# Reordering VectorE and ScalarE work in the feed-forward groups of a one-layer language-model tower

**Profiler page.** How to read it: one execution, slowest core, us unless ns; L and a number is a source line. 1 busy time by engine, 2 the same in 40 slices (tenths; PEclk the granted TensorE clock), 3 DMA queues, 4 the chain that set the end, 5 groups by cost and what they waited for, 6 DMA issues and landing times. The chain is left out here.

```text
span 1121.7 us, 28488 instructions
## 1 busy us (share of the span) xinstructions
PE 977.6 (87%) x10976; PEld 854.7 (76%) x11008; DVE 748.7 (67%) x1516; ACT 663.6 (59%) x1768; POOL 311.2 (28%) x336
## 2 busy tenths in 40 slices
PE   2987988999989998899998998877889888988987
PEld 1776787798878988889887887765677777767876
DVE  3797855677556775657656576575677686776757
ACT  1465777777566775767767656643445463454534
POOL 6775000021112210221112221270415143250423
PEclk9999979999999999999999999988999898998989
DMA  5497691644446435455364263450535243351423
GB/s 183 119 249 234 202 254 30 138 82 119 110 86 142 97 103 126 87 123 111 87 145 87 67 177 113 77 171 17 152 93 152 61 127 113 90 164 48 147 74 115
DMA packets 105953, 136.62 MB, mean 122 GB/s; under 512 B 11608, under 2 KB 89840, under 8 KB 105712
## 3 DMA queue, kind: packets, MB, share of 16 engines
q0 software_dynamic: 20736, 63.21, 23.7%
q1 hardware_dynamic: 85104, 71.84, 23.1%
HBM read 97.18 MB, written 37.75 MB: 120 GB/s over the span
## 5 line engine op out<-in xcount | busy, mean ns | idle before, releaser
L805 ACT ACTIVATE probs<-ps,neg_max 128x128 f32<-128x128 f32 (+1 forms) x512 | 236.0, 530 | 34.4 <-DVE neg_max L1055 33.1
L1055 DVE TENSOR_REDUCE neg_max<-ps 128x2 f32<-128x512 f32 (+1 forms) x192 | 133.0, 693 | 120.3 <-PE ps L1396 119.4
L659 POOL DMA_INDIRECT leaf_rows<-leaf,leaf_at x128 | 128.3, 1003 | 215.1 <-DVE leaf_at L1195 180.8
L1592 PE MATMUL ps<-wo_hi,m_hi 128*128 128x256 f32 x384 | 120.9, 315 | 16.8 <-DVE m_lo L1181 16.8
L1364 PE MATMUL ps<-q_stack,r_stack 97*128 97x64 bf16 x1536 | 117.6, 234 | 19.3 <-ACT att_b L817 9.1
L908 ACT ACTIVATE acts<-ps,small 128x512 f32<-128x512 f32 x96 | 64.9, 676 | 108.7 <-remote 56.8
L805 ACT ACTIVATION_READ_ACCUMULATOR probs<-ps,neg_max 128x1 f32 x512 | 129.1, 260 | 0.0
L1406 PE MATMUL ps<-ident,probs 128*128 128x128 f32 x768 | 120.4, 280 | 2.1 <-ACT probs L805 2.1
L1364 PEld LDWEIGHTS ps<-q_stack,r_stack 97*128 97x128 bf16 x1536 | 98.6, 112 | 27.6 <-ACT att_b L817 17.3
L1592 PE MATMUL ps<-wo_lo,m_hi 128*128 128x256 f32 x384 | 116.1, 302 | 0.0
L1592 PE MATMUL ps<-wo_hi,m_lo 128*128 128x256 f32 x384 | 115.8, 301 | 0.0
(11 more groups left out here) (135 smaller groups left out, 2131.1 us busy)
## 6 DMA issues: line engine op xcount, KB each, us to landing
qk_d<-parts SPq DMA_DIRECT2D x32, 384.0 KB, 3.5
q_stack<-qk_d SPq DMA_DIRECT2D x48, 256.0 KB, 5.7
k_stack<-qk_d SPq DMA_DIRECT2D x192, 64.0 KB, 2.8
k_stack<-qk_d SPq DMA_DIRECT2D x48, 128.0 KB, 4.7
h_d<-h_new SPq DMA_DIRECT2D x8, 512.0 KB, 3.6
v_d<-v_out SPq DMA_DIRECT2D x8, 512.0 KB, 4.9
v_in<-v_d SPq DMA_DIRECT2D x8, 512.0 KB, 5.8
y_d<-y1s POOLq DMA_DIRECT2D x32, 128.0 KB, 4.0
```

The lines of the kernel that those rows point to most:

```text
L659: pool.indirect_dma_start(leaf_rows[r][:, i, :], None, leaf, off).then_inc(leaf_loaded[r], 16)
L805: ins = nc.scalar.activation(pr[:, cols], sc[:, cols], ACT.Exp, bias=neg_max[:, x:x + 1], accum_out=sums[par][:, x // XB, x % XB:x % XB + 1])
L1055: nc.vector.tensor_reduce(neg_max[:, s * XP[par]:(s + 1) * XP[par]], ps[:, 2 + s % 2, :].rearrange("p (x s) -> p x s", x=XP[par]), AX.X, A ...
L1592: ins = nc.tensor.matmul(ps[:, 6 + i // 2, (i % 2) * C:(i % 2 + 1) * C], a[p % 2][m][:, i * P:(i + 1) * P], b[:, tile(p, m), :], start=(p ...
```

**Old kernel.**

| what | value |
|---|---|
| time, median of 3 runs | 1132.11 us |
| the profiled execution: its time, its span | 1123.55 us, 1121.7 us |
| TensorE matmul busy | 977.6 us (87%) |
| VectorE busy | 748.7 us (67%) |
| ScalarE busy | 663.6 us (59%) |
| GpSimd busy | 311.2 us (28%) |
| combine matmuls, 3 x 384 (L1592) | 120.9 + 116.1 + 115.8 us |
| TensorE idle for a late `m_lo` ahead of them | 16.8 us |
| mean DMA traffic | 122 GB/s |

**Computes.**

```
h = tok_weight[x] + (lora_A[x] @ lora_B) * 8 / sqrt(8)
h = h + attention(layernorm(h))          # scores q.k + q.embk[rel], values v + embv[rel], then @ Wproj + bproj
x = layernorm(h)
logits = x @ W_in.T + b_in               # 8 trees x 255 nodes
acts = silu(logits)
current = root of each tree
for d in range(7):                       # go right where the node's logit is positive
    moves = (logits > 0)[current]
    current = child(current, moves)
    dmap += one_hot(current)
out = h + (acts * dmap) @ W_out.T        # only nodes on the path count
```

**Modification.**

- VectorE, `trees`: `turns` and the decision stand ahead of the previous tree's subtraction in all trees (`low(g, 0)` moves from tree 1 to between `turns` and `decide` of tree 2); `leaf_add` comes after `low`; the norm of the next group is cut in two, its statistics at tree 1 and its rest at tree 3.
- ScalarE, `trees`: `leaf_silu` of tree p runs after the silu of tree p + 3 and not p + 2; the root of the variance after tree 1 and not 2; at the end of a group `copy_x3` stays ahead of `leaf_silu`, but in the first group it comes behind it.
- SyncE: the load of the next h waits for the first leaf of the group before the present one and not for that group's output, and is issued ahead of the store.
- The last attention tail, inside the first group: two PSUM banks (0 and 1) where one was used, no waits between its halves, and its steps at trees 5, 7 and 9.

```diff
-        TAIL_BACK_AT, TAIL_YT_AT, TAIL_PROJ_AT = (4, 5), (6, 7), (8, 8, 9, 9)
+        TAIL_BACK_AT, TAIL_YT_AT, TAIL_PROJ_AT = (5, 5), (7, 7), (9, 9, 9, 9)
...
-        def tail_bank(g):
-
-            return 0 if last(g) else 7
+        def tail_bank(g, n):
+
+            return n if last(g) else 7
...
-                need(sp, out_ready, g - 1)
+                need(sp, leaf_done, LT * (g - 2) + 1)
...
                     load_h(g + 1, 1 - par)
+                    store(g - 1, half, 1 - par)
+
+            def last3(g, half, par):
+                store(g - 1, half, 1 - par)
                 store(g, half, par)
...
                     if first(g) and p in TAIL_YT_AT:
-                        tail_yt(G - 1, TAIL_YT_AT.index(p))
+                        tail_yt(G - 1, 0)
+                        tail_yt(G - 1, 1)
                     silus(g, p)
-                    if p == PAR - 1 and following:
+                    if p == PAR - 1 and following and not first(g):
                         copy_x3(g + 1, 1 - par)
-                    if p - 2 in LEAVES:
-                        leaf_silu(g, p - 2)
-                    if p == 2 and following:
+                    if p - 3 in LEAVES:
+                        leaf_silu(g, p - 3)
+                    if p == PAR - 1 and first(g):
+                        copy_x3(1, 1)
+                    if p == 1 and following:
                         root3(g + 1)
...
+            def norm_stats(g, half, par):
+                dve.wait_ge(h3_loaded[par], 16 * (half + 1))
+                need(dve, xn3_ready, g)
+                layer_norm_stats(dve, g, h3[par], stats3, mv3, ln3, var3, chain3)
+
+            def norm_rest(g, par):
+                layer_norm_rest(dve, g, h3[par], mv3, ln3, None, std3, norm3, chain3)
+
+            def last_tail(p):
+                for a in range(2):
+                    if TAIL_BACK_AT[a] == p:
+                        tail_norm(G - 1, 1, a)
+                for a in range(2):
+                    if TAIL_PROJ_AT[2 * a + 1] == p:
+                        tail_proj(G - 1, a)
+
             def trees(g, half, par, following):
                 for p in range(PAR + 2):
-                    early = p == 3 and following
-                    if p - 1 in LEAVES and not early:
+                    if p - 1 in LEAVES:
                         turns(g, p - 1)
-                    if first(g) and p in TAIL_BACK_AT:
-                        tail_norm(G - 1, 1, TAIL_BACK_AT.index(p))
-                    if first(g) and p in TAIL_PROJ_AT:
-                        tail_proj(G - 1, TAIL_PROJ_AT.index(p) // 2)
-                    if p < PAR and not early:
+                    if p == 2:
+                        low(g, 0)
+                    if p < PAR:
                         decide(g, p)
-                    if p - 1 in LEAVES and not early:
+                    if p - 1 in LEAVES:
                         index(g, p - 1)
-                    if p - 4 in LEAVES:
-                        leaf_add(g, par, p - 4)
-                    if 1 <= p <= PAR and not early:
+                    if first(g):
+                        last_tail(p)
+                    if 2 <= p <= PAR:
                         low(g, p - 1)
                     if p == (9 if first(g) else 8) and following:
                         low_x3(g + 1, 1 - par)
+                    if p == 1 and following:
+                        norm_stats(g + 1, half + par, 1 - par)
+                    if p == 3 and following:
+                        norm_rest(g + 1, 1 - par)
+                    if p - 4 in LEAVES:
+                        leaf_add(g, par, p - 4)
                     if p - 3 in LEAVES:
                         leaf_dots(g, half, par, p - 3)
...
-                    if p == 2 and following:
-
-                        def between():
-                            turns(g, 2)
-                            decide(g, 3)
-                            index(g, 2)
-                            low(g, 2)
-
-                        front3(g + 1, half + par, 1 - par, between)
...
                 if a == 0:
                     pe.wait_ge(y_summed, g + 1)
                     pe.wait_ge(y2_copied, 4 * (g + 1))
-                else:
+                elif not last(g):
                     pe.wait_ge(yn_ready, 2 * g + 1)
...
-                if t == 2:
+                if t == 2 and not last(g):
                     pe.wait_ge(proj_ready, 2 * g + 1)
```

More of the change, by code:

```diff
@@ L199, in layer_norm, with layer_norm_stats @@
         def layer_norm(dve, call, src, st, mvt, lnt, dst, variance, std, done, chain, between=lambda: None):
+            layer_norm_stats(dve, call, src, st, mvt, lnt, variance, chain)
+            between()
+            layer_norm_rest(dve, call, src, mvt, lnt, dst, std, done, chain)
+        def layer_norm_stats(dve, call, src, st, mvt, lnt, variance, chain):
             n = [call * LN_LINKS]
@@ L216, in layer_norm, with layer_norm_rest, link @@
             nc.vector.tensor_scalar(lnt[:, 0, :], mvt[:, :, 1], EPS, None, ALU.add).then_inc(variance, 1)
-            between()
+        def layer_norm_rest(dve, call, src, mvt, lnt, dst, std, done, chain):
+            n = [call * LN_LINKS + 2]
+            def link(ins):
+                n[0] = n[0] + 1
+                ins.then_inc(chain, 1)
+                dve.wait_ge(chain, n[0])
             dve.wait_ge(std, call + 1)
@@ L608, in body3 @@
                     load_h(g + 1, 1 - par)
+                    store(g - 1, half, 1 - par)
+            def last3(g, half, par):
+                store(g - 1, half, 1 - par)
                 store(g, half, par)
-            groups(sp, lambda: None, body3, store)
+            groups(sp, lambda: None, body3, last3)
             for s in out_stored:
@@ L826, in tail_yt @@
                 act.wait_ge(yt_full, 2 * g + m + 1)
-                nc.scalar.activation(yt[:, m, :], ps[:, tail_bank(g), :], ACT.Copy).then_inc(yt_copied, 1)
+                nc.scalar.activation(yt[:, m, :], ps[:, tail_bank(g, m), :], ACT.Copy).then_inc(yt_copied, 1)
             def y1_done(g, half, par, s):
@@ L1086, in tail_norm @@
                         yn[:, b, :].rearrange("p (h d) -> p h d", h=H),
-                        ps[:, tail_bank(g), j * C:(j + 1) * C].rearrange("p (d h) -> p h d", h=H),
+                        ps[:, tail_bank(g, a), j * C:(j + 1) * C].rearrange("p (d h) -> p h d", h=H),
                         sums[par][:, :, b:b + 1].to_broadcast([P, H, HD]), ALU.mult)
@@ L1092, in tail_proj @@
                 dve.wait_ge(proj_full, 2 * g + a + 1)
-                nc.vector.tensor_tensor(yn[:, 2 * a:2 * a + 2, :], ps[:, tail_bank(g), :].rearrange("p (i c) -> p i c", i=2),
+                nc.vector.tensor_tensor(yn[:, 2 * a:2 * a + 2, :], ps[:, tail_bank(g, a), :].rearrange("p (i c) -> p i c", i=2),
                                         bp[:, :].unsqueeze(1).to_broadcast([P, 2, C]), ALU.add).then_inc(proj_ready, 1)
@@ L1458, in tail_back @@
                         t = 2 * a + j
-                        ins = nc.tensor.transpose(ps[:, tail_bank(g), j * C + m * P:j * C + (m + 1) * P], y1c[:, m, t * P:(t + 1) * P], ident[:])
+                        ins = nc.tensor.transpose(ps[:, tail_bank(g, a), j * C + m * P:j * C + (m + 1) * P], y1c[:, m, t * P:(t + 1) * P], ident[:])
                 ins.then_inc(y_back, 1)
@@ L1464, in tail_yt @@
                     pe.wait_ge(yn_ready, 2 * (g + 1))
-                else:
+                elif not last(g):
                     pe.wait_ge(yt_copied, 2 * g + 1)
                 for i in range(TILES):
-                    ins = nc.tensor.transpose(ps[:, tail_bank(g), i * P:(i + 1) * P], yn[:, i, m * P:(m + 1) * P], ident[:])
+                    ins = nc.tensor.transpose(ps[:, tail_bank(g, m), i * P:(i + 1) * P], yn[:, i, m * P:(m + 1) * P], ident[:])
                 ins.then_inc(yt_full, 1)
@@ L1478, in tail_proj @@
                 for m in range(CM):
-                    ins = nc.tensor.matmul(ps[:, tail_bank(g), i * C:(i + 1) * C], yt[:, m, t * P:(t + 1) * P], wp[:, m, :],
+                    ins = nc.tensor.matmul(ps[:, tail_bank(g, t // 2), i * C:(i + 1) * C], yt[:, m, t * P:(t + 1) * P], wp[:, m, :],
                                            start=(m == 0), stop=(m == CM - 1))
```

**After the run.** The kernel now needs 5.1% less time.

The changed kernel took 1072.41 us (median of 4 runs, 1068.85 to 1074.23) against 1130.53 us (median of 4, one run more than above). The ratio is 0.9486, with a 95% interval of 0.9448 to 0.9525: 58 us less, where 34 us had been forecast.

The account below looks back on a forecast made before the run. TensorE was taken to bound the feed-forward groups, so only its idle time and clock could be won. Gains of 40 and 6 us less losses of 4 and 8 gave 34 us, hence 1098 us, range 1080 to 1124.

Parts of the forecast that it names:

- TensorE bounds these groups, and its pauses are what can be won: Eight feed-forward groups: TensorE busy 42.03 of 48.0 us in a middle one; some 4.5 of 5.2 us waits come back.
- The cause of the late m_lo, "ScalarE's leaf silu stands ahead of the last tree's silu": Middle group: TensorE waits 2.4 us for the last m_lo, as ScalarE's leaf silu waits for dot products before that silu.
- 1.5 us for the clock in a middle group: Middle group: of 3.4 us full clock lost around TensorE's pauses, 1.5 us were counted as won.
- 8 us for new pauses of a busier VectorE: All groups: VectorE, at 34.23 busy us in a shorter group, would open new pauses costing 8 us in total.
- 6 us in the first group, by two banks and later steps of the attention tail: First group: TensorE's waits of 3.3, 5.4 and 6.2 us would shrink, saving about 6 us.
- 4 us in the second group for rows of h that the tail writes late: Second group: the last projection comes later, so statistics ahead of the turn decision may wait some 4 us.
- The way to the other side, that early statistics would wait for h in every group, and the time be about 1140 us: Every group: VectorE's stricter order delays reach steps by 1.5 us, waits only move; slower by over 1% had chance 0.06.
- 40 + 6 - 4 - 8: Gains of 40 us (6 in each of six middle groups, 4 in the last), 6 in the first; losses 4 and 8.

**Why the time fell by 58 us and not by 34.**

**Main cause.** In the trees with gathered leaves VectorE and ScalarE went round in a ring: VectorE's dot products of a leaf, ScalarE's leaf silu that waits for them, ScalarE's silu and rounding (m_hi) of the next tree, which stand behind it, VectorE's subtraction (m_lo), and the next dot products. One round took 5.5 us where TensorE needs 4.8 us for such a tree, and TensorE met the difference as a pause of 2.4 us at each group's end, in most groups with a stretch at the lower clock around it. With the leaf silu one tree later that ring is open; with the leaf add behind the subtraction a second one, over the leaf add, is open too. These two edits alone, put into the kernel before, gave 1084.6 us against 1127.6, 43 of the 58 us, 15 of them in the first group. They belong together: the leaf silu alone gave 1114.2 us, all of it in the first group, as the leaf add ahead of m_lo kept a ring of 5.2 us, and the leaf add alone 1163.4 us, 34 us slower, with a ring of 7.1 us. The rest of the change (turn decisions first, statistics early with an early load of h, and the new attention tail) gave some 23 us alone.

Over all eight groups TensorE's waits fell from 58.7 to 20.2 us, and its busy time for the same matmuls from 339.8 to 318.5 us: of the 60 us that the profiles differ by in the groups, some 38 are pauses and some 21 busy time at a higher granted clock.

**TensorE bounds these groups, and its pauses are what can be won: right as the account of what was to be won.** Of 5.8 us of pauses in a middle group 1.5 are left, 4.3 us; about 4.5 had been counted. What set the pace in the trees with leaves was the ring, in which TensorE has no part.

**The cause of the late m_lo, "ScalarE's leaf silu stands ahead of the last tree's silu": half of it.** With the leaf silu alone moved, middle groups still took 47.9 us, as the leaf add ahead of m_lo took over the wait.

**1.5 us for the clock in a middle group: this step failed, too small by more than half.** Two falls of the clock went, at about 1.4 us each by groups that differ in one fall alone (44.9 against 43.4 us). TensorE's busy time fell by 3.4 us for the same matmuls, with the granted clock from 0.93 to 1.00. With the pauses that makes 7.7 to 7.8 us in groups 2 to 6, where 6 had been forecast. The last group gave 5.8 us for a forecast 4.

**8 us for new pauses of a busier VectorE: this step failed.** In the middle groups there are none; in the first group 1.4 us ahead of a reach step, for a late decision, is new. VectorE is busy for 33.6 of 40.1 us, but its own waiting for m_hi fell at the same time (19.0 us in all feed-forward groups, 48.8 before). A share of busy time says nothing of pauses: the order in which an engine waits for others sets them.

**6 us in the first group, by two banks and later steps of the attention tail: wrong in size and cause.** The group gained 11.3 us, and with the old tail put back it took 3 us less still (58.2 against 61.2), with the whole kernel at 1069.6 us, the same within its interval. The waits for y2c (ScalarE's copy of the transposed attention output, which TensorE projects), which had been laid on the single bank, came from ScalarE's 15.1 us of standing in front of leaf silus; the leaf silu moved alone, with the copy of the next group's x behind it, brought the first group from 72.5 to 57.3 us.

**4 us in the second group for rows of h that the tail writes late: right in kind, too large.** VectorE's statistics wait 2.6 us for them there, and that group takes 41.7 us where the others take 40.1, so 1.6 us. With the old tail, projecting a tree earlier, that wait was about the same (2.5 us).

**The way to the other side, that early statistics would wait for h in every group, and the time be about 1140 us:** it did not come, because the load is issued about 19 us ahead of them. The wait would have been real, the time not: with the load late again the kernel took 1099.7 us, VectorE waiting 3.1 us for h in a middle group, and was still faster than the kernel before (0.973).

In sum, the forecast had 34 us (40 + 6 - 4 - 8). The profiles have 60: 38.8 in groups 2 to 6, 4.3 in group 1, 5.8 in the last, 11.3 in the first. The 26 us between them are the 8 us of pauses that never came, 9 in groups 2 to 6, nearly all of it the clock, 5 in the first group, and 2 each in group 1 and the last.

**What to carry to other kernels.**

When two in-order engines feed each other, write down the ring of one iteration with the time of each piece, compare its sum with what the bounding engine needs (here 5.5 against 4.8 us), and look for a side result (here the leaf) whose steps stand ahead of the main ones on both engines. Take it out of the way on both at once (here one tree later on ScalarE, behind the main step on VectorE), since on one engine alone it may bring nothing where it was meant to (the 1.5% of the leaf silu alone was all in the first group) or cost 3%. A wait at one place can have its cause in another engine's queue: before laying it on a buffer, look at what the releasing engine itself stood waiting for. And a load moves with its consumer: an earlier use without an earlier issue gave back some 28 of 58 us.

**What the hardware showed that was not expected.**

Pauses of TensorE of 1.7 to 2.4 us, in stretches otherwise busy, were enough for the granted clock to fall to its lower level (1.2 GHz) at or behind them, but not always: groups of the same kernel with nearly the same pauses took 46.1 us at a mean clock of 1.00 and 48.0 us at 0.93, and 43.4 us at 1.00 and 44.9 us at 0.96. Which of the two a group gets is not settled by these runs. The groups whose pauses were all 0.9 us or less (the changed kernel's groups 2 to 6) show 1.00 throughout. The stages that all kernels share also varied between profiles: the first logits matmul came at 716.8 us in the kernel before and at 718.7 to 730.4 us in the seven others, for a reason that stays open, so kernels of this length are better compared by group than by span.
